# A fused convolution and channel-attention kernel: attention steps placed one group earlier on three engines, squares divided differently, group norm's steps ahead of centring

## The edit

The attention parts are issued one group earlier in the programs of TensorE, VectorE and ScalarE. VectorE squares groups 0, 3 and 4 rather than 0, 2 and 4, and ScalarE group 2 rather than 3. VectorE's sums of slot 6 move from the end of a pass to the beginning of the next. The group norm's statistics stand ahead of `normalise_next(1)`, of `sums_next(2)`, of TensorE's `centre_next(3)` and, for the root, of `one_root` of slot 2.

```diff
@@ -56,9 +56,8 @@
 RING = 4
 LAG = 2
 DUO_COLS = DUO * GRP * 2
-SQ_A = (1, 3, 5, 6)
+SQ_A = (1, 2, 5, 6)
 SQ_V = tuple(g for g in range(GROUPS) if g not in SQ_A)
-SQ_SLOT = {2: 0, 4: 2}
 MIX_BANKS = ((2, 3, 4), (2, 3, 4, 5))
 FIN_BANKS = ((0, 1, 4), (5, 0, 1, 4))
 ONE_BANKS = (5, 6)
@@ -595,9 +594,9 @@
                         norm_root(h * PAIRS + i)
                         one_root(i - 1, 0)
                         one_root(i - 1, 1)
-                        one_root(i - 1, 2)
                         if i < PAIRS:
                             group_root(h * PAIRS + i)
+                        one_root(i - 1, 2)
                         for slot in range(3, GROUPS):
                             one_root(i - 1, slot)
                 else:
@@ -817,25 +816,24 @@
                     for g in range(GROUPS):
                         if front:
                             transposes(g)
-                        if back and g in (4, 5):
-                            attention(g)
+                        if back and g in (1, 4, 6):
+                            attention({1: 0, 4: 5, 6: 8}[g])
                         if front and g:
                             mix(g - 1)
+                        if back and g in (2, 3):
+                            attention({2: 2, 3: 4}[g])
                         if g in (2, 4, 6):
                             centre_next(g // 2 - 1)
-                        if back and g in (1, 2):
-                            attention({1: 0, 2: 2}[g])
                     if back:
-                        attention(8)
+                        attention(9)
                     if front:
                         mix(GROUPS - 1)
                     if back:
-                        attention(9)
                         final(0)
-                        centre_next(3)
                     if front:
                         pe.wait_ge(gnstat, n + 1)
                         nc.tensor.matmul(gn_ps, gnavg, gst[:, 0:2], start=True, stop=True).then_inc(gn_ready, 1)
+                    centre_next(3)
                     if back:
                         for f in range(1, GROUPS - 1):
                             final(f)
@@ -1017,17 +1015,17 @@
                     for g in range(GROUPS):
                         if front:
                             gated(g)
-                        if back and g == 5:
+                        if back and g == 4:
                             act.wait_ge(max_ready, prev + 1)
                             nc.scalar.activation(ex[:, :], lg[:, :], ACT.Tanh,
                                                  bias=sm[:, 0:1]).then_inc(tanh_ready, 1)
+                        if back and g == GROUPS - 1:
+                            act.wait_ge(wpa_ready, prev + 1)
+                            nc.scalar.activation(wpa[:, :], small[:, S_WPA:S_WPA + C], ACT.Copy).then_inc(wpa_kept, 1)
                         if front and g:
                             keep_mix(g - 1)
                         if g in (2, 4, 6):
                             square_next(g // 2 - 1)
-                        if back and g == GROUPS - 1:
-                            act.wait_ge(wpa_ready, prev + 1)
-                            nc.scalar.activation(wpa[:, :], small[:, S_WPA:S_WPA + C], ACT.Copy).then_inc(wpa_kept, 1)
                     if front:
                         keep_mix(GROUPS - 1)
                     square_next(3)
@@ -1245,11 +1243,11 @@
                             v.tensor_copy(gblk[lo64, lo64], small[lo64, S_GRAM:S_GRAM + C]).then_inc(gram_kept, 1)
                             v.tensor_copy(gblk[r64, r64], small[r64, S_GRAM:S_GRAM + C]).then_inc(gram_kept, 1)
                             v.tensor_copy(ysum[:, :], small[:, S_GRAM + C:S_GRAM + C + 1]).then_inc(gram_kept, 1)
-                        if s == 1:
                             dve.wait_ge(gram_kept, (prev + 1) * 3)
 
                             v.scalar_tensor_tensor(out=un[:, :], in0=wqkT[:, lo64], scalar=ysum[:, 0:1], in1=nbqk[:, lo64],
                                                    op0=ALU.mult, op1=ALU.add)
+                        if s == 1:
                             dve.wait_ge(ht_ready, prev + 1)
 
                             v.scalar_tensor_tensor(out=h1[:, :], in0=bqk[:, :], scalar=ysum[:, 0:1],
@@ -1313,29 +1311,50 @@
 
 
 
-                    if back:
-                        attention(0)
-                    for g in range(GROUPS):
-                        if back and g:
-                            attention(g)
+                    def attention_of(*parts):
+                        if back:
+                            for s in parts:
+                                attention(s)
+
+                    def skips_of(*groups):
                         if front:
-                            skip(g)
-                            if g in SQ_SLOT:
-                                mix_square(SQ_SLOT[g])
-                        if g in (3, 5):
-                            normalise_next(g // 2 - 2)
-                            sums_next(g // 2 - 1)
-                    if back:
-                        attention(7)
+                            for g in groups:
+                                skip(g)
+
+                    attention_of(0)
+                    if i > 1:
+                        sums_next(-1)
+                    skips_of(0)
+                    attention_of(1)
+                    skips_of(1)
+                    attention_of(2)
+                    skips_of(2)
+                    attention_of(3)
+                    if front:
+                        mix_square(SQ_V[0])
+                    attention_of(4)
+                    skips_of(3)
+                    normalise_next(-1)
+                    attention_of(5)
+                    sums_next(0)
+                    skips_of(4)
+                    attention_of(6)
+                    normalise_next(0)
+                    if front:
+                        mix_square(SQ_V[1])
+                    skips_of(5)
+                    sums_next(1)
+                    skips_of(6)
+                    attention_of(7)
                     if front:
                         mix_square(SQ_V[-1])
-                    normalise_next(1)
-                    sums_next(2)
                     if front:
 
                         dve.wait_ge(squared_v, (n + 1) * len(SQ_V))
                         dve.wait_ge(squared_a, (n + 1) * len(SQ_A))
                         v.tensor_reduce(gst[:, 0:2], gsum[:, :, :], AX_X, ALU.add).then_inc(gnstat, 1)
+                    normalise_next(1)
+                    if front:
                         dve.wait_ge(gn_ready, n + 1)
                         v.tensor_scalar(gst[:, 3:5], gn_ps, -1.0, None, ALU.mult).then_inc(gn_step, 1)
                         dve.wait_ge(gn_step, n * 4 + 1)
@@ -1345,6 +1364,8 @@
                         dve.wait_ge(gn_step, n * 4 + 2)
                         v.tensor_scalar(gst[:, 6:7], gst[:, 5:6], -1.0, EPS_GN, ALU.mult, ALU.add).then_inc(gn_step, 1)
                         dve.wait_ge(gn_step, n * 4 + 3)
+                    sums_next(2)
+                    if front:
                         if n:
                             dve.wait_ge(silu3_ready, n * GROUPS)
                         if back:
@@ -1380,10 +1401,11 @@
                     sums_next(4)
                     if front:
                         skip_sum(GROUPS - 1)
-                    for slot in (5, 6):
-                        normalise_next(slot - 1)
-                        sums_next(slot)
+                    normalise_next(4)
+                    sums_next(5)
+                    normalise_next(5)
                     if not front:
+                        sums_next(GROUPS - 1)
                         normalise_next(GROUPS - 1)
 
                 for i in range(PAIRS + 1):
```

## The computation

```python
# x is (32, 64, 56, 56) fp32: two layers, one after the other
mu, var = x.mean(axis=1), x.var(axis=1)                   # layer norm over channels
x1 = (x - mu) * rsqrt(var + 1e-5) * ln_g + ln_b
x2 = silu(dw_conv(x1, w_dw3))
s = dw5(x2) + dw7_dilated(x2) + dw1x9(x2) + dw7x1(x2)
g = sigmoid(x2.mean(axis=(2, 3)) @ w_gate.T)
s = s * g
m = einsum('oc,bchw->bohw', w_mix, s)
m = group_norm(m, 8 groups) * gn_g + gn_b
x = x + 0.1 * (s + alpha * silu(m))
...
q, k, v = 1x1 conv of x with standardised weights, 8 heads of 8 channels
q, k = l2_normalize(q), l2_normalize(k)                   # along the 3136 pixels
attn = softmax(einsum('bhdn,bhen->bhde', q, k) * temperature)
x = x + proj(einsum('bhde,bhen->bhdn', attn, v))
```

## The kernel as it stood

| | before |
|---|---|
| median of 3 runs | 1330.64 us (1328.56 to 1330.93) |
| the profiled execution | 1330.79 us, span 1328.6 us |
| PE busy in the span | 1186.1 us, 89% |
| PEld | 730.9 us, 55% |
| DVE | 925.4 us, 70% |
| ACT | 804.0 us, 61% |
| POOL | 223.9 us, 17% |

### One profiled run, no edit

The page is one execution under the profiler, slowest core; times in us unless marked ns, Lnnn a source line. Parts: engine busy times, 40 slices in busy tenths (PEclk is TensorE's granted clock), DMA queues, the critical chain, the costliest instruction groups (busy, mean ns, idle before and its releaser), DMA issues.

```text
span 1328.6 us, 24867 instructions
## 1 busy us (share of the span) xinstructions
PE 1186.1 (89%) x7974; PEld 730.9 (55%) x7974; DVE 925.4 (70%) x1888; ACT 804.0 (61%) x1350; POOL 223.9 (17%) x176
## 2 busy tenths in 40 slices
PE   5665999999999888989998499999999988999896
PEld 5652555555555566656665355555555555665554
DVE  4997766667664488877887566666766636767775
ACT  2434666666665666665664166666667657667762
POOL 8992000000000033333333400000000000000000
PEclk9997999999999899999998699999999999999998
DMA  8866444444442244544444564444444400333212
GB/s 159 172 137 214 125 124 123 120 116 121 124 123 68 32 101 122 128 116 134 131 98 98 162 197 124 124 119 115 123 124 123 122 1 1 122 127 143 97 50 97
DMA packets 157413, 154.70 MB, mean 116 GB/s; under 512 B 99408, under 2 KB 149200, under 8 KB 153376
## 3 DMA queue, kind: packets, MB, share of 16 engines
q1 hardware_dynamic: 156272, 153.44, 42.3%
q10 hardware_dynamic: 1072, 0.35, 0.2%
HBM read 127.55 MB, written 26.21 MB: 116 GB/s over the span
## 4 chain that ended last, share of the span: by engine, by line
PE 57%; issue 17%; DVE 14%; POOL 9%; ACT 2%; DMA 0%; POOLq 0%; SPq 0%; ACTq 0%; DVEq 0%
PE ps L665 36%; PE ps L648 6%; PE ps L651 5%; POOL sg L490 5%; DVE xball L1311 2%; PE ps L720 2%; PE ps L746 2%; DVE zs L1217 2%; DVE xball L1365 2%; PE ps L811 2%; POOL rstd L584 2%; DVE var L1205 2%; DVE xball L1231 1%; PE ps L732 1%; DVE ps L1238 1%
## 5 line engine op out<-in xcount | busy, mean ns | idle before, releaser
L665 PE MATMUL ps<-xs,tabs 128*128 128x432 f16 (+3 forms) x1344 | 249.3, 341 | 1.0 <-DVE xs L1162 1.0
L665 PE MATMUL ps<-xs,mb 128*128 128x432 f16 (+3 forms) x1344 | 249.0, 341 | 0.0
L943 ACT ACTIVATE zs<-ps 127x448 f32 (+1 forms) x128 | 122.2, 955 | 192.8 <-PE ps L665 192.7
L665 PEld LDWEIGHTS ps<-xs,tabs 128*128 128x128 f16 x1344 | 131.4, 98 | 111.3 <-issue 1.8
L665 PEld LDWEIGHTS ps<-xs,mb 128*128 128x128 f16 x1344 | 131.5, 98 | 109.9
L1160 DVE CAST xs<-xs 128x448 f16<-128x448 f32 x128 | 50.4, 394 | 173.3 <-ACT xs L923 173.2
L936 ACT ACTIVATE xs<-xs 63x864 f16<-63x864 f16 x128 | 116.6, 911 | 30.9 <-DVE xs L1144 20.2
L1144 DVE TENSOR_TENSOR xs<-zs,xs 128x448 f16<-128x448 f16 (+1 forms) x128 | 120.4, 941 | 19.1 <-DVE xs L1141 7.7
L811 PE MATMUL ps<-xball,ftb 128*128 128x448 f32 x224 | 109.1, 611 | 15.8 <-DVE ftb L1302 9.4
L584 POOL TENSOR_TENSOR rstd<-var,k 128x8 f32<-128x8 f32 x56 | 94.2, 1681 | 167.9 <-DVE var L1208 167.9
L937 ACT ACTIVATE xs<-xs 63x864 f16<-63x864 f16 x128 | 117.8, 920 | 1.5
(11 more groups left out here) (149 smaller groups left out, 1821.2 us busy)
## 6 DMA issues: line engine op xcount, KB each, us to landing
xball<-x SPq DMA_DIRECT2D x20, 1568.0 KB, 9.5
tabs<-tabm_dram SPq DMA_DIRECT2D x64, 448.0 KB, 3.4
mb<-tabm_dram SPq DMA_DIRECT2D x64, 448.0 KB, 3.6
y<-xball SPq DMA_DIRECT2D x15, 1568.0 KB, 5.5
xs<-x SPq DMA_DIRECT2D x8, 896.0 KB, 6.4
xs<-x SPq DMA_DIRECT2D x8, 672.0 KB, 5.3
xs<-x SPq DMA_DIRECT2D x3, 1568.0 KB, 11.4
tabs<-tab_dram SPq DMA_DIRECT2D x64, 63.0 KB
```

Of the source, the lines that this page charges most:

```text
L665: mm = nc.tensor.matmul(bank[:, cols(lo, hi)], tm[j][:, a, o:o + P], x2h[:, j % 2, b, cols(lo + d, hi + d)], start=(n_ == 0), stop=(n_ == ...
L943: nc.scalar.activation(channel(c)[0:VALID, :], ps[0:VALID, 2 + j % 2, 0:COLS], ACT.Copy).then_inc(conv_kept, 1)
```

## Expected

With TensorE and VectorE nearly full, the chain from softmax through group norm's statistics to SiLU's affine terms bounds a pass. Savings of 3.5 us (second half) and 2 us (first), about 6 off 1330.6, gave 1325 us, between 1313 and 1335.

## On the chip

The kernel now needs 0.57% less time.

| | before | after |
|---|---|---|
| first comparison, median of 7 runs each | 1330.64 us | 1321.69 us (1319.57 to 1330.59) |
| ratio after to before, 95% interval | | 0.9943 (0.9924 to 0.9962) |
| second comparison, the same two kernels on one chip | 1330.66 us, 15 runs | 1320.11 us, 6 runs |
| ratio, 95% interval | | 0.9924 (0.9910 to 0.9937) |
| the profiled execution of the first comparison | 1330.79 us, span 1328.6 us | 1330.59 us, span 1328.4 us |

A forecast was written before the change was run, and what follows sets the result against it.

The forecast's parts named there:

- The second half, forecast 0.5 us a pass: Second half of the batch: softmax's product 1.96 us sooner, less 1.42 us; about 0.5 us a pass, 3.5 us over seven.
- the term for the longer way: Second half, softmax's product to group norm's statistics: 2.97 us becomes 4.4 us through one more mixing product and small products.
- The first half, forecast 0.3 us a pass: First half of the batch: reordered statistics and moved sums save 0.3 us a pass, 2 us in all.
- the state after: First half, last VectorE square to SiLU after the change: some 5.3 us again, from adding the reordered steps.
- this baseline: First half before the change: last VectorE square ends at 549.60, SiLU starts at 554.99, 5.39 us later.
- The wait for GpSimd's root: First half: VectorE's affine step stands behind slot 2's normalisation, whose GpSimd root (1.63 us) comes late; the gain is lost.
- its two reasons: First half: GpSimd's root of slot 2 (1.63 us) now follows the group's root and later sums.
- the sums of slot 6, moved to the next pass: First half: these sums (0.68 us) leave the path to the next attention chain but fill the pass's busier part.

## Afterwards

### Why the prediction was right in its total and wrong in a term

**The main cause.** The change is faster because attention's chain reaches TensorE a group sooner in the passes of the second half, and because TensorE's clock drops less often. With the new attention order in the second half alone the kernel took 1322.24 us against 1330.66, which is 8.4 us less; the whole change took 10.5 us less on the same chip, and with all of it in the first half alone 3.2 us less. In the passes of the second half the softmax's product starts 9.60 instead of 11.36 us after the pass begins, and the pass takes 27.02 instead of 27.80 us. The part with group norm's statistics works against the gain: the whole change without it took 1313.23 us, 16.2 us less than before.

**The second half, forecast 0.5 us a pass: right in kind, too small.** It measured 0.79. The softmax's product came 1.76 us sooner (forecast 1.96, a whole group), but the piece behind it, down to the group norm's statistics, grew by 0.97 us and not by 1.42. It was 2.97 us before, the forecast added a mixing product of 1.02 us and 0.4 us of small products for 4.4 us, and it measured 3.94. So the term for the longer way was put 0.45 us too high; why it came out shorter wasn't tried.

**The first half, forecast 0.3 us a pass: wrong in sign at full clock.** The forecast took 5.39 us from VectorE's last square to SiLU as the state before and some 5.3 us as the state after. The measured length after was 5.76 us. And the 5.39 came from a pass in which TensorE's clock was halved on the centring of slot 3 (2.04 us, against 1.13 at full clock). The pass one earlier, at full clock, has 4.38 us there, and goes from the statistics to the last of the affine steps in 2.81 us where the other takes 3.83. The step that failed first is this baseline: a slowed row was taken for the normal one, 1.01 us too long. The state after was also put 0.46 us too short. The last square did end 0.99 us sooner, the way from it to SiLU grew by 1.38 us, and at full clock a pass took 36.74 us before and 37.12 after, a loss of 0.38 us. The wait for GpSimd's root, which the forecast had named as what eats the gain, is there: 1.13 us in front of the normalisation of slot 2. Of its two reasons, the root's place behind the group's root and the later sums, the trace shows the second alone: GpSimd stood idle for 0.38 us ahead of that root until the sums came. The forecast also let the sums of slot 6, moved to the next pass, count for a part of its 0.3 us; with and without this move, the group norm part left out, the pass took 35.88 and 35.92 us.

**How large the loss is.** The attention order by itself gains in the first half as well: alone there, the kernel took 1320.01 us with passes of 35.92 us. With the group norm's statistics moved ahead as well, only in the first half, it took 1327.43 us with passes of 37.12. The whole change without the group norm part took 1313.23 us (against 1329.47), and its passes 35.88. So the group norm part costs 1.24 us in each of seven passes, nearly 9 us by the traces; by the medians it is 7.4 us on one chip (first half alone) and 5.7 us over two chips (16.2 and 10.5 us less than before). That is more than half of what the whole change gains, and why the traces say more than the medians stays open. It comes with VectorE's sums of slot 2: with the group norm part they stand behind its steps and start 18.07 us into the pass, without it at 16.76, and the root, the normalisation and the sums of slot 3 follow 1.2 to 1.3 us later as well. The wait for that root, not SiLU's late start, is most of it: with the affine steps put ahead of the normalisation SiLU started 1.89 us sooner, and the pass lost only the 0.32 us by which VectorE's wait fell (1.13 to 0.81 us). The other 0.81 us of wait stay, since the root of slot 2 comes as late as before this edit; that moving the root forward would take them away as well wasn't tried apart from the rest of the group norm part. From VectorE's sums of slot 3 to the next pass it is 14.82 to 14.83 us in every full-clock pass of every variant traced. The Trainium skill, page "PSUM — Partial Sum Buffer", section "Engine vs sequencer instructions", states that the queues of VectorE, ScalarE and GpSimd are strict FIFO. By that rule a wait ahead of one normalisation holds up everything behind it on VectorE, and the trace agrees: the sums of slot 3 start 22.30 us into the pass behind a wait of 1.13 us, 21.97 behind one of 0.81, and 21.09 with none.

**The clock, which the forecast left out.** Before, five of seven passes of the first half and two of seven of the second ran for 3.4 us at a granted clock of half (1.2 instead of 2.4 GHz), at some 1.0 and 1.45 us each, together 7.9 us. Ahead of these stretches TensorE was busy 2.94 of 4.70 us and 2.79 of 4.50 us, while it waited for the softmax. Windows of before (length, then busy us and instructions of PE first), the first of them at the same place of the pass that ran wholly at full clock:

```profile
507.70:512.40 4.70, 2.94 (x23) 1.98 (x24) 3.24 (x13) 3.01 (x11) 1.63 (x1) 1.00 0.02 3
544.50:549.20 4.70, 2.94 (x23) 1.94 (x24) 3.24 (x13) 3.01 (x10) 1.63 (x1) 1.00 0.00 0
1258.00:1262.50 4.50, 2.79 (x20) 1.30 (x18) 3.02 (x10) 3.48 (x13) 0.00 (x0) 1.00 0.02 4
```

With the whole change, at about the same places of the passes, it was busy 4.47 of 4.80 us and 3.31 of 4.10 us:

```profile
581.00:585.80 4.80, 4.47 (x26) 2.46 (x26) 4.11 (x12) 3.32 (x11) 1.64 (x1) 1.00 0.01 2
1258.50:1262.60 4.10, 3.31 (x18) 1.51 (x18) 2.94 (x10) 3.24 (x12) 0.00 (x0) 1.00 0.02 4
```

With the whole change one pass of seven in the first half still had such a stretch in one profiled execution and two in the other, 23.9 to 24.2 us into the pass, and in the second half it came only with the long stop and into the pass behind it. With the new order in one half only, the other half kept its half-clock passes: five in the first half with the second half's order changed, two in the second with the first half's; with the attention order alone changed in the first half none of its seven passes had one. So they follow the order of work. The idle time ahead of them can't be all that decides: the pass that ran at full clock, 36.74 us long, was as idle at that place, 2.94 of 4.70 us. That idle time has a part in it is argued and wasn't tried by itself. The Trainium skill, page "TensorE: Matmul & The Clock Gate", section "Part 1: The HAM clock gate", says that a hardware block watches how busy the array is and gates its clock to half. The trace agrees as far as the stretches went away where TensorE was busier, but the same 2.94 of 4.70 us stood ahead of a pass's half clock and of full clock.

**The sum.** Second half: 7 x 0.79 = 5.5 us from the order and 2 x 1.45 = 2.9 us from the clock. First half: six passes of 0.38 us lost by the order, 2.3 us (the first of the seven stayed at 36.2 to 36.3), and 5 x 1.0 - 1.3 = 3.7 us gained by the clock. Together 9.8 us, where 9.0 and 10.5 us were measured. The forecast of 6 us less (1325 us) lay close by luck: the clock, which it had at nothing, brought 2.9 + 3.7 = 6.6 us, and made up for a first half that lost 2.3 us where 2 us of gain were forecast.

### What to carry to other kernels

Look at the granted clock of the very pass from which a baseline is read, and at a second pass: the same work took 37.75 us here and 36.74 us one pass earlier. Moving a chain of small dependent products one group forward pays by the wait that it takes away less the work that now stands behind it, and the granted clock has to be read anew, since half-clock stretches can come or go with the order. On an engine whose order sets the end of a stage, work moved ahead of an operation also delays what that operation's operand needs (here a root of 1.6 us on GpSimd): with group norm's statistics brought forward the sums for that root came 1.3 us later, and a pass 1.24 us.

### What the runs showed of the hardware that was not expected

The half-clock stretches can come at nearly the same place of pass after pass: before, five in a row began 16.1 to 16.7 us after the start of a pass, while the pass ahead of them, 36.74 us long and as idle there, had none. And TensorE made two stops, of 2.68 and 1.68 us, with nothing to wait for, at the same places of the second half in both profiled executions of the whole change. They and the half clock around them lengthened three passes by 6.7 us in all; the other executions of that kernel took some 9 us less, so this isn't the whole difference. In the kernel with only the first half's attention order changed there was one stop, of 2.13 us, in a second half that was that of before. Their cause stays open.
